# A second multiplication, by 1.0, in GpSimd's spreading of the later queries

## The chip, the cores and the metric

The kernel runs on one core of a Trainium2 chip. The metric is device time in microseconds (us). Before the change the median of three runs is 476.04 us (475.17 to 476.60). The engines are named as the profile names them: PE (TensorE, matrix products; PEld is its loading of weights), DVE (VectorE), ACT (ScalarE), POOL (GpSimd) and SP (SyncE, which issues the transfers).

## The reference

The program is one transformer block on 16 sequences of 256 tokens with 128 features: attention with 16 heads of 8 features, then a mixture of 8 experts (2 per token, with a capacity) and 2 shared experts. The conditioning vector gives each sequence a scale and shift before either part and a gate behind it.

```
h = layernorm(x) * (1 + ca) + sa
Q, K, V = heads(h Wq), heads(h Wk), heads(h Wv);  Q, K = rope(Q), rope(K)
attn = softmax(causal(Q K^T / sqrt(8)))
x = x + ga * (attn V) Wo
h = layernorm(x) * (1 + cb) + sb
top 2 of softmax(h gate_w^T), renormalised, dropped beyond the capacity
x = x + gb * (sum over experts of weight * down(silu(gate h) * up h) + shared experts)
```

## The kernel before, in words

The program is written engine by engine: each engine has a list of stages, sorted by due times in the tables `ONCE`, `ATTENTION` and `FEED`, and runs them strictly in that order; semaphores tie the engines together. The change touches no table and no wait.

Attention runs over 16 sequences b, one every 15 us or so, from about 47 us of the span to about 285 us. For one sequence PE multiplies queries by keys twice: once for row maxima (L1216, reduced on DVE at L974), and once more, with the negative maxima carried along as additional rows, for the exponentials (L1250 and L1254, exponentials on ACT at L757). The second time the first 128 queries and all else that involves the first 128 keys go through L1250 (rounds 0 to 7). The last four rounds (8 to 11, L1254) take the later 128 queries against the later 128 keys. There four heads stand in one 104-row operand, so the queries must be spread: for each of four heads g, a copy of the later queries with every row that belongs to another head set to zero. This is `q_late`, [104, 4, 4, 128]; the copy for head g is q_all times the column `own[:, g]`, which holds ones and zeros. ACT makes the copies 0 and 1 (`late_by_act`, L767), POOL the copies 2 and 3 (`late_by_pool`, L572): 104 rows of 512 numbers each, 16 sequences, 32 instructions on POOL. `q_late` has two buffers. PE waits for both of POOL's copies (semaphore `late_odd`) before round 8.

Behind the two copies POOL's list has, for a typical sequence: the residual sum `x1` (L626), the variance and its power for a later layernorm (L525, L527), and then for the causal mask six `mask` stages (L619, an affine select over the exponentials: four of 128x512, two of 128x1024), with the rope sum `add` (L606) and the low part `lo` (L612) between them. PE's products with the values (L1270) wait for the masks.

While the last sequences of attention run, the first groups of the expert part begin: POOL raises e to the power of the logits (`rexp`, L646) and counts the tokens of each expert (`cum`, L655); DVE picks the two experts (L1048 to L1058); a layernorm on POOL and ACT (L525 to L640, L833) precedes the next group's transposition on PE (L1308). L640, in that layernorm, is the one place where POOL already runs a `tensor_scalar` with two multiplications, by -1.0 and by 1.0. From about 287 us on the experts have the chip for themselves and `late_by_pool` does not occur any more.

Of the kernel before, what the change touches and what calls it, by code (L numbers as in the profile page):

```python
# [10 lines left out]
ALU = mybir.AluOpType  # L11
# [14 lines left out]
KM = KS + 2 * NG  # L26
# [180 lines left out]
def block_kernel(nc, x, wqkv, wo, gate_w, wgu, wd, c, wmod, rope, out):  # L207
# [3 lines left out]
    with ExitStack() as ctx:  # L211
        def sb(name, shape, dt=F32):
            return ctx.enter_context(nc.sbuf_tensor(name, shape, dt))
# [4 lines left out]
        def sem(name):  # L218
            return ctx.enter_context(nc.semaphore(name))
# [56 lines left out]
        own = sb("own", [P, NG])  # L276
# [87 lines left out]
        own_steps, own_made, late_even, late_odd = sem("own_steps"), sem("own_made"), sem("late_even"), sem("late_odd")  # L364
# [148 lines left out]
        def _(pool):  # L513
# [51 lines left out]
            def late_by_pool(b, g2):  # L565
                pool.wait_ge(max_put, 16 * NA * (b + 1))
                pool.wait_ge(q_loaded[b % NQ], 16 * 3 * (b // NQ + 1))
                if b == 0:
                    pool.wait_ge(own_made, 1)
                if b >= NL:  # L570
                    pool.wait_ge(exp_scores, NR * (b - NL + 1))
                g.tensor_scalar(q_late[b % NL][0:KM, :, g2, :], q_all[b % NQ][0:KM, :, P:S].bitcast(F32),  # L572
                                own[0:KM, g2:g2 + 1], None, ALU.mult).then_inc(late_odd, 1)

            def ones_v(_, n):
                pool.wait_ge(v_clear[n], 1)
# [82 lines left out]
            def weigh(i, k):  # L659
                if k == NSH:  # L660
# [6 lines left out]

            run("pool", {"w_low": w_low, "mask_rows": mask_rows, "ones_rows": ones_rows, "clear_late": clear_late, "own_rows": own_rows,
                         "late_pool": late_by_pool, "ones_v": ones_v,
                         "feed_constants": feed_constants, "rstd": rstd_of, "add": add, "lo": lo, "mask": mask, "x1": x1,  # L670
                         "rstd2": rstd2_of, "rexp": rexp, "cum": cum, "weigh": weigh}, {("rstd", 0)})
# [755 lines left out]
```

## Time and profile before

| | |
|---|---|
| median of 3 runs | 476.04 us (475.17 to 476.60) |
| the profiled execution's own time | 474.54 us |
| its span in the trace | 472.8 us |
| PE busy | 444.7 us, 94% of the span |
| DVE busy | 388.3 us, 82% |
| POOL busy | 375.1 us, 79% |
| ACT busy | 307.9 us, 65% |
| chain that ended last | PE 82%, DVE 11%, ACT 2%, POOL 1%, issue 3% |

The span is the time from the first to the last instruction in the trace; 1.74 us of the profiled execution lie outside it. Matmuls overlap in PE's pipeline, so a busy PE need not be at its peak; for this kernel the useful reading is where PE stands idle, and what ended the idle time.

### The profile page before, as it was taken

How to read it: one execution, taken by the hardware profiler on the slowest of the kernel's cores; microseconds unless marked ns; L12 is line 12 of the kernel's file. 1: busy time of each engine (PE TensorE's matmuls, PEld its weight loads, DVE VectorE, ACT ScalarE, POOL GpSimd, SP SyncE). 2: the span in 40 equal slices, each digit the busy share in tenths (PEclk: the TensorE clock that was granted, in tenths of full speed). 3: DMA queues.
4: the chain of work that ended last, by engine and by line, in shares of the span. 5: the costliest groups of instructions: out<-in, count | busy, mean ns of one | idle time of the engine just before them, and what ended most of it. 6: DMA issues, size and time to landing. Idle time of an engine off the chain costs nothing.

```text
span 472.8 us, 9588 instructions
## 1 busy us (share of the span) xinstructions
PE 444.7 (94%) x3120; PEld 327.6 (69%) x3150; DVE 388.3 (82%) x839; ACT 307.9 (65%) x586; POOL 375.1 (79%) x409
## 2 busy tenths in 40 slices
PE   3488999999999999999999789999999999999996
PEld 3455677666766677667766467878787868787885
DVE  5668988898988988889876829889797979798865
ACT  8452777776877777777778774747475656465453
POOL 4743888888888787887787879998998888888664
PEclk9999999999999999999999999999999999999999
DMA  7557334333532333333340040404032133240410
GB/s 206 158 153 202 102 120 126 103 107 108 153 113 90 121 96 122 109 99 95 105 132 22 3 180 1 179 3 179 0 126 100 70 133 115 89 177 25 156 70 22
DMA packets 37130, 50.48 MB, mean 107 GB/s; under 512 B 5208, under 2 KB 29816, under 8 KB 36056
## 3 DMA queue, kind: packets, MB, share of 16 engines
q1 hardware_dynamic: 35624, 47.37, 30.8%
q10 hardware_dynamic: 1456, 2.49, 1.8%
q8 instruction: 25, 0.41, 0.3%
q14 instruction: 25, 0.20, 0.1%
HBM read 38.30 MB, written 10.63 MB: 103 GB/s over the span
## 4 chain that ended last, share of the span: by engine, by line
PE 82%; DVE 11%; issue 3%; ACT 2%; POOL 1%; DMA 1%; SPq 0%; DVEq 0%; POOLq 0%; ACTq 0%
PE ps_b L1369 11%; PE ps_s L1216 10%; PE ps_o L1270 9%; PE ps_s L1163 8%; PE ps_s L1165 8%; PE ps_s L1164 8%; PE ps_s L1250 5%; PE ps_s L1214 5%; DVE mx L974 3%; PE ps_s L1254 3%; PE ps_a L1314 1%; PE ps_t L1283 1%; DVE xn L889 1%; PE ps_b L1186 1%; PE ps_b L1163 1%
## 5 line engine op out<-in xcount | busy, mean ns | idle before, releaser
L974 DVE TENSOR_REDUCE mx<-ps_s 128x2 f32<-128x512 f32 (+1 forms) x192 | 125.7, 683 | 28.0 <-PE ps_s L1216 26.2
L757 ACT ACTIVATE probs<-ps_s 128x512 f32<-128x512 f32 x192 | 108.5, 594 | 45.8 <-PE ps_s L1250 26.9
L665 POOL TENSOR_TENSOR v_ones<-v_ones,k_apart 128x512 f32<-128x512 f32 x64 | 99.1, 1564 | 20.0 <-DVE v_ones L1105 13.4
L619 POOL TENSOR_SCALAR_AFFINE_SELECT probs<-probs 128x512 f32<-128x512 f32 (+1 forms) x96 | 75.1, 793 | 29.2 <-ACT probs L757 28.5
L1216 PE MATMUL ps_s<-k_apart,q_all 96*128 96x512 f32 x192 | 95.1, 515 | 1.0 <-DVE mx L974 0.5
L824 ACT ACTIVATE turned<-ps_s 128x512 f32<-128x512 f32 x80 | 47.1, 594 | 45.2 <-PE ps_s L1165 44.5
L1105 DVE TENSOR_TENSOR v_ones<-turned,ps_s 128x512 f32<-128x512 f32 x80 | 54.2, 680 | 23.4 <-ACT turned L824 8.6
L1124 DVE TENSOR_TENSOR q_late<-v_ones,q_late 128x512 fp32r<-128x512 f32 x64 | 60.5, 947 | 1.3 <-ACT q_late L848 0.8
L848 ACT ACTIVATE q_late<-v_ones 128x512 fp32r<-128x512 f32 x64 | 40.3, 630 | 27.2 <-POOL v_ones L665 25.9
L572 POOL TENSOR_SCALAR q_late<-q_all,own 104x512 fp32r<-104x512 f32 x32 | 50.2, 1578 | 4.2 <-DMA q_all<-mT 4.1
L1270 PE MATMUL ps_o<-probs,v_ones 128*32 128x128 f32 (+1 forms) x1024 | 51.6, 330 | 1.4 <-POOL probs L619 1.4
L1214 PE MATMUL ps_s<-mask_q,ident_b 128*128 128x256 bf16 (+1 forms) x162 | 49.3, 304 | 2.3 <-issue 1.3
L1369 PE MATMUL ps_b<-q_late,q_all 128*128 128x512 f32 (+1 forms) x192 | 50.9, 384 | 0.1
L1250 PE MATMUL ps_s<-q_all,k_apart 104*128 104x256 f32 x256 | 48.3, 291 | 0.4 <-DMA q_all<-mT 0.2
L646 POOL TENSOR_TENSOR ex<-euler,ldif 128x32 f32<-128x32 f32 x8 | 46.3, 5782 | 0.0
L1214 PEld LDWEIGHTS ps_s<-mask_q,ident_b 128*128 128x128 bf16 x192 | 18.5, 96 | 38.6 <-DVE mx L974 17.8
L1250 PEld LDWEIGHTS ps_s<-q_all,k_apart 104*128 104x128 f32 x256 | 40.6, 190 | 4.0 <-DMA q_all<-mT 0.9
L1369 PEld LDWEIGHTS ps_b<-q_late,q_all 128*128 128x128 f32 x192 | 35.5, 188 | 7.1 <-DVE q_late L1124 0.3
L1270 PEld LDWEIGHTS ps_o<-probs,v_ones 128*32 128x32 f32 x1024 | 26.4, 109 | 19.0 <-issue 8.6
L1216 PEld LDWEIGHTS ps_s<-k_apart,q_all 96*128 96x128 f32 x192 | 38.4, 200 | 1.0
L1163 PE MATMUL ps_s<-hilo,wgu_hi 128*128 128x512 f32 x80 | 33.3, 417 | 0.0
L1163 PE MATMUL ps_s<-gates_mid,wgu_hi 128*128 128x512 f32 x80 | 32.9, 412 | 0.0
(187 smaller groups left out, 952.4 us busy)
## 6 DMA issues: line engine op xcount, KB each, us to landing
k_apart<-comb_rows SPq DMA_DIRECT2D x8, 2048.0 KB, 7.1
qk_rows<-hilo SPq DMA_DIRECT2D x32, 256.0 KB, 2.3
k_apart<-qk_rows SPq DMA_DIRECT2D x188, 32.0 KB
q_all<-qk_rows SPq DMA_DIRECT2D x45, 128.0 KB, 2.9
k_late<-qk_rows SPq DMA_DIRECT2D x48, 64.0 KB, 2.0
out<-x_all SPq DMA_DIRECT2D x7, 256.0 KB, 2.5
wmod_sb<-in_wgu ACTq DMA_DIRECT2D x5, 256.0 KB, 3.1
q_all<-mT SPq DMA_DIRECT2D x64, 8.0 KB
```

What stands on the lines that cost most here:

```text
L619: g.affine_select(out=v, in_=v, compare_op=ALU.is_ge, fill=0.0, base=0, pattern=[[0, NA if u < NG else 2 * NA], [1, P]], channel_multiplie ...
L665: g.tensor_tensor(h, h, w.rearrange("i (t e p) -> i e t p", t=T, e=E)[:, k - NSH], ALU.mult).then_inc(hid_weighed, 1)
L757: s.activation(probs[u][:, 512 * half:512 * half + 512], ps_s[2 + r % 2][:, :], ACT.Exp, scale=SCALE).then_inc(exp_done, 1)
L974: v.reduce_max(mx[:, 1 if heads == 2 else 0, NG * a + head:NG * a + head + heads], ps_s[r % 2][:, :].rearrange("p (g q) -> p g q", g=heads ...
L1105: v.tensor_tensor(hid[(NX * i + k) % NH], silu[k % 2], ps_s[2 * (k % 2) + 1][:, :], ALU.mult).then_inc(hid_ready, 1)
L1124: v.tensor_tensor(hid_lo[n % NH], hid[(NX * i + k) % NH], hid_hi[n % NH].bitcast(F32), ALU.subtract).then_inc(hid_lo_done, 1)
L1163: mm(dst, w_hi, x_hi, start=True, stop=False)
L1214: mm(view[:, :, keys - P:keys], ident_b[:, :], mask_q[:, 0:heads, :], start=True, stop=False, skip_group_check=True)
L1216: mm(view[:, :, :], q_all[b % NQ][0:KS, a, P * t:P * t + P], k_apart[b % NQ][0:KS, a, head:head + heads, 0:keys], start=False, stop=True, ...
L1250: ins = mm(bank[:, S * m:S * m + S], k_apart[b % NQ][0:KM, a, g, 0:P], q_all[b % NQ][0:KM, a, :], start=m == 0, stop=m == 1, skip_group_ch ...
L1270: ins = mm(ps_o[W * a:W * a + W, row:row + w], v_ones[b % NV][:, t, NG * a + g, :], probs[NG + a // 2 if t else u][:, at:at + w], start=u ...
L1369: ins = mm((ps_b, ps_o)[j][:, 0:cols.stop - cols.start], w, part[:, cols], start=k == 0, stop=k == NX - 1 and m == 2, skip_group_check=True)
```

## The change

One instruction gets a second operation. `tensor_scalar` takes an input, a first scalar (here the column `own[:, g]`), a second scalar, and the two operations. Before, there was no second scalar and one multiplication. Now the second scalar is 1.0 and the second operation a multiplication too, so that the result is the same. The number of instructions on every engine, their order and their waits are the same.

```
-                                own[0:KM, g2:g2 + 1], None, ALU.mult).then_inc(late_odd, 1)
+                                own[0:KM, g2:g2 + 1], 1.0, ALU.mult, ALU.mult).then_inc(late_odd, 1)
```

## Rows read from the trace of the kernel before

**Rows 1.** Stretches: us, busy PE, PEld, DVE, ACT, POOL (instructions), PE clock, DMA.
```profile
62.00:257.00 195.00, 192.40 (x1785) 136.39 (x1800) 169.59 (x328) 144.84 (x292) 158.95 (x173) 1.00 0.35 107
107.00:137.00 30.00, 28.41 (x247) 20.10 (x254) 28.54 (x52) 22.34 (x46) 25.23 (x28) 1.00 0.38 118
257.00:272.00 15.00, 11.96 (x116) 7.78 (x117) 12.85 (x38) 11.30 (x21) 12.90 (x16) 1.00 0.02 4
272.00:287.00 15.00, 13.82 (x123) 9.61 (x122) 5.59 (x20) 10.69 (x21) 12.32 (x11) 1.00 0.37 142
```

**Rows 2.** POOL's groups by shape: line, form, count, busy us, mean ns, idle before.
```profile
L572 POOL TENSOR_SCALAR q_late<-q_all,own 104x512 fp32r<-104x512 f32 x32 | 50.2, 1578 | 4.2 <-DMA q_all<-mT 4.1
L619 POOL TENSOR_SCALAR_AFFINE_SELECT probs<-probs 128x512 f32<-128x512 f32 x64 | 40.1, 641 | 2.3 <-ACT probs L757 1.8
L612 POOL TENSOR_TENSOR hilo<-qk,hilo 128x512 fp32r<-128x512 f32 x16 | 20.5, 1279 | 3.0 <-ACT hilo L729 3.0
L557 POOL TENSOR_SCALAR_AFFINE_SELECT own_parts<-own_parts 128x4 f32<-128x4 f32 x1 | 0.2, 191 | 0.1
```

**Rows 3.** Single lines of POOL: count, shortest/median/longest ns.
```profile
L525 POOL TENSOR_SCALAR ve<-mv x24: 219/228/590, 4.4 to 410.1; 128x2 f32<-128x2 f32 x16, 128x4 f32<-128x4 f32 x8
L640 POOL TENSOR_SCALAR shift<-ve x8: 199/199/202, 247.5 to 412.1; 128x4 f32<-128x4 f32 x8
L572 POOL TENSOR_SCALAR q_late<-q_all,own x32: 1565/1572/1742, 47.1 to 273.6; 104x512 fp32r<-104x512 f32 x32
```

**Rows 4.** Timeline of one sequence, POOL, then PE; brackets: idle before, releaser.
```profile
149.42 1.09 POOL L619 TENSOR_SCALAR_AFFINE_SELECT probs<-probs 128x1024 f32<-128x1024 f32 x1 [1.35 <-ACT probs L757]
150.50 3.12 POOL L572 TENSOR_SCALAR q_late<-q_all,own 104x512 fp32r<-104x512 f32 x2
157.53 1.28 POOL L606 TENSOR_TENSOR qk<-turned 128x512 f32<-128x512 f32 x1 [1.00 <-DVE turned L966]
...
159.11 0.87 PE L1254 MATMUL ps_s<-q_late,k_late 104*128 104x512 f32 x2
```

**Rows 5.** Waits in total: what POOL's masks waited for.
```profile
POOL probs L619 <- ACT probs L757: 28.5, 29, 2.4
```

**Rows 6.** Timeline of POOL at the passage from attention to the experts.
```profile
253.64 3.13 POOL L572 TENSOR_SCALAR q_late<-q_all,own 104x512 fp32r<-104x512 f32 x2
256.74 0.73 POOL L626 TENSOR_TENSOR x_all<-wmod_sb,x_all 128x256 f32<-128x256 f32 x1
257.43 0.63 POOL L619 TENSOR_SCALAR_AFFINE_SELECT probs<-probs 128x512 f32<-128x512 f32 x1
258.03 5.46 POOL L646 TENSOR_TENSOR ex<-euler,ldif 128x32 f32<-128x32 f32 x1
263.46 4.08 POOL L619 TENSOR_SCALAR_AFFINE_SELECT probs<-probs 128x512 f32<-128x512 f32 x5
...
272.01 3.13 POOL L572 TENSOR_SCALAR q_late<-q_all,own 104x512 fp32r<-104x512 f32 x2
275.10 0.73 POOL L626 TENSOR_TENSOR x_all<-wmod_sb,x_all 128x256 f32<-128x256 f32 x1
275.79 2.41 POOL L619 TENSOR_SCALAR_AFFINE_SELECT probs<-probs 128x512 f32<-128x512 f32 x4
```

**Rows 7.** Timeline of DVE and ACT in the same stretch.
```profile
257.00 0.19 DVE L1030 TENSOR_TENSOR ldif<-ps_a,lmax 128x32 f32<-128x32 f32 x1
263.61 2.75 DVE L1050 TENSOR_TENSOR sel<-key,top 128x32 f32<-128x32 f32 x1
268.52 0.19 DVE L1058 TENSOR_TENSOR sel_b<-sel 128x32 bf16<-128x32 f32 x1
...
265.25 1.08 ACT L757 ACTIVATE probs<-ps_s 128x512 f32<-128x512 f32 x2 [1.50 <-PE ps_s L1254]
```

**Rows 8.** Timeline of PE in the same stretch: products that waited.
```profile
264.15 0.64 PE L1270 MATMUL ps_o<-probs,v_ones 128*32 128x256 f32 x8 [1.20 <-POOL probs L619]
266.68 0.74 PE L1250 MATMUL ps_s<-q_all,k_apart 104*128 104x256 f32 x4 [0.23 <-DMA q_all<-mT]
269.89 0.19 PE L1323 MATMUL ps_a<-sel_b,before_b 128*128 128x32 bf16 x1 [1.22 <-POOL past L655]
273.77 0.66 PE L1308 MATMUL ps_a<-ident,gates_ends 128*128 128x128 f32 x4 [1.14 <-ACT gates_ends L833]
278.25 1.07 PE L1270 MATMUL ps_o<-probs,v_ones 128*32 128x256 f32 x16
```

## The prediction

> **What bounds the kernel now.** I read the page's shares first: PE is busy for 94% of the span and makes up 82% of the chain that ended last, POOL 1% of it. Then I cut the span into stretches, because the changed instruction occurs only between 47 and 275 us. The reader is to see there that from 62 to 257 us PE stands idle for 195.00 - 192.40 = 2.60 us in all, 1.59 us of it between 107 and 137 us [rows 1]. From 257 to 287 us it is idle for 3.04 + 1.18 = 4.22 us [rows 1]. So a cheaper instruction on POOL can give back at most about 6.8 us, and most of that sits in the 30 us in which attention passes into the experts. After that the instruction is gone. POOL was busy for 158.95 of the 195 us, 12.2 of every 15 [rows 1]: it has room, but not much.
>
> Next I read what POOL does behind the two copies of a typical sequence. The pair ends at 153.62 us and PE takes the copies at 159.11 us, 5.5 us later [rows 4]. POOL itself then waits: 1.00 us for DVE before the next sum, 1.35 us for ACT before a mask [rows 4], 28.5 us over all masks for ACT's exponentials [rows 5].
>
> **What the instruction costs now, and then.** One multiplication over 104x512 takes 1578 ns in the mean, with 1565 shortest and 1572 in the middle [rows 2, 3]: it is the instruction's own pace, hardly lengthened by neighbours. That is odd for an operation with one input: the affine select, also one input, does 128x512 in 641 ns, and even a subtraction with two inputs and the same fp32r output takes 1279 ns [rows 2]. So neither size nor output type explains 1578.
>
> The trace has one line with the new form, on a tiny tile. L640, two multiplications on 128x4, takes 199 ns, always; L525, one operation on 128x2 or 128x4, takes 219 at the shortest and 228 in the middle [rows 3]. The form with two operations is thus not dearer at the start but 20 to 29 ns cheaper, and it stands beside the affine select's 191 ns on 128x4 [rows 2]. A different path through POOL's code for the two forms is my reading. Four numbers per row say nothing on the pace per number, so I bound it. Lower end: the affine select's pace, 641 ns. Upper end: the present pace paid for each multiplication, 199 + 2 x (1578 - 228) = 2.9 us. I take 0.64 us, since in the fixed part the new form is nearest to the affine select's row; 1.28 us, the two-input pace, would give the same kernel time but for some 0.3 us.
>
> The Trainium skill speaks against this choice: "GPSIMD Engine Reference", section 7, gives a chain of dependent fp32 operations 4 cycles per element, and two multiplications in a row are such a chain. An estimate by that figure, 512 x 8 / 1.2 GHz + 0.2, is 3.6 us per instruction; a time paid for each number is weighed as rival D. The same page, section 3.1, has bodies of up to two operations bound by the port at about one cycle per element, an estimate of 0.64 us; the 1578 ns of the single multiplication agree with neither.
>
> **The sum.** At 0.64 us POOL is freed of 32 x (1.578 - 0.64) = 30 us, 1.87 us per pair.
>
> In the thirteen sequences between 62 and 257 us nothing of it reaches the end, but for contention: PE leaves 2.60 us in 195, and POOL's gain turns into longer waits for ACT and DVE, as at 157.53 [rows 4, 5]. If that cover were gone (a POOL without waits), POOL's time would count in full. I take 0.2 us for it.
>
> In the passage POOL is late. The pair at 253.64 would end 1.87 us sooner, at 254.90; the residual sum (0.69 from start to start) and the first mask (0.60) would end at 256.2 [rows 6]. The power L646 then waits for DVE's difference, which ends at 257.19 [rows 7]: it starts at 257.2 instead of 258.03, 0.83 us sooner, and 1.04 us of the gain are lost in that wait. Behind it stand five masks, back to back for 4.08 us [rows 6]. PE waited 1.20 us for the first of these [rows 8]; that falls to about 0.4, but PE's next step waits for a transfer (0.23 us at 266.68 [rows 8]) that was started before and gives the 0.83 back. What counts is the chain on DVE: `sel` starts at 263.61 and lasts 2.75 us, against 0.19 for `sel_b`, as many numbers, until POOL's fourth mask has ended (263.46 + 3 x 0.64 + 1.09 = 266.5) [rows 6, 7]. With the masks 0.83 us sooner, DVE gets through 0.8 us sooner, since the fifth mask waits for the exponential that ends at 266.33 [rows 7]. `sel_b`, the count on POOL, PE's wait of 1.22 us, the layernorm and PE's wait of 1.14 us at 273.77 all follow from it [rows 7, 8]: 0.8 us off the end, once.
>
> The trace's behaviour at `sel` is what the Trainium skill's "SBUF — State Buffer", section "Who interferes with whom", states: a DVE instruction with two SBUF inputs waits for a GpSimd instruction that reads SBUF. By its full exclusion the copies themselves would hold DVE up for 1.57 us each; the trace shows no such wait beside them that I can single out.
>
> The last pair, at 272.01, frees the four masks that end at 278.20 [rows 6]; PE begins the products on them at 278.25 without idle time before it [rows 8], so no gain there. After 287 us nothing changes but the shift.
>
> Sum: 0.8 + 0.2 = 1.0 us. Against the profiled execution 474.54 - 1.0 = 473.5; the median of the runs lies 1.50 us above that execution, so the prediction is 476.04 - 1.0 = 475.0 us. That is less than 0.3% (1.43 us), about what a measurement of this kernel tells from no change.
>
> **The rivals.**
>
> A is the forecast: a fast instruction, of which little arrives: 475.0.
>
> B: the fast instruction, and DVE gains as well. For it: the 1.59 us of PE's idleness between 107 and 137 us [rows 1], where DVE is busy 28.54 of 30 us, and 13 pairs x 1.87 = 24 us fewer of the 159 us for which POOL is busy from 62 to 257 us. Against it: PE's other stretches have no idle time to give, and a faster copy is as dense on the memory as a mask, beside which `sel` stood. If the idle time of 107 to 137 us goes beside A's gain: 475.0 - 1.6 = 473.4.
>
> C: the second multiplication costs and gains nothing, 1.58 us stays: 476.0. For it: nothing forces the code to have two paths, and the 20 ns of rows 3 may come from addition against multiplication.
>
> D, the other side: the multiplication by 1.0 is paid for each number. Its place is the passage first. At 2.0 us per instruction (0.43 more) the pair at 253.64 delays the power and with it `sel` and the layernorm by 0.85 us; the pair at 272.01 delays the masks by another 0.85, and PE, which had 0.05 us to spare at 278.25 [rows 8], waits: 476.04 + 0.85 + 0.8 = 477.7. The sequences before still hide it (12.2 + 0.85 = 13.1 of 15). From about 2.5 us on they don't: at 2.9 us POOL needs 12.2 + 2.65 = 14.9 of 15 us and can't take back any wait for ACT, about 2.4 us per sequence in rows 4; with 0.8 us lost in each of 13 and 4 in the passage the time would be near 490. For it: it is one more operation; against it: the 199 ns of L640 [rows 3].
>
> **How the numbers follow.** A 0.38, of which 0.08 fall past the bound of 0.3% by scatter; B 0.28, of which 0.01 stays within; C 0.14, within; D 0.20, two thirds of it near 477.7 and a third toward 490, 0.02 of it within the bound. Faster: 0.08 + 0.27 = 0.35. Same: 0.30 + 0.01 + 0.14 + 0.02 = 0.47. Slower: 0.18. The likeliest, A, has its own range from 474.0 to 476.0. To hold 8 in 10 the range goes down to 472.8 (B) and up to 478.8 (D at 2.0 us); D toward 490 is left out with 0.07, and the outer parts of B and of the middle of D.
>
> **What would show it.** L572 near 640 ns, with POOL busy for some 345 us; L646's first start moved by 0.8 us, then waiting for DVE; `sel` shorter or sooner; PE's waits at L1323 and L1308 smaller; the masks' total wait for ACT grown from 28.5 us. L572 at 1578 would mean C, above 1.7 D. The prediction is wrong if PE's idle time between 62 and 257 us changes by more than a microsecond, in either direction.

## The result and the profile after

The changed kernel takes 473.59 us (median of 11 runs, 472.52 to 476.54) against 477.30 us (11 runs, 474.85 to 478.92) for the kernel before, measured beside it. The ratio, of the means, is 0.9939, with a 95% interval from 0.9917 to 0.9961: 1.9 to 4.0 us faster. A repeat, e0_all below, gave 0.9948 (0.9920 to 0.9977). The profiled execution takes 473.11 us with a span of 471.4 us, 1.4 us less than before.

POOL's groups by shape, in the same columns as [rows 2]:

```profile
L619 POOL TENSOR_SCALAR_AFFINE_SELECT probs<-probs 128x512 f32<-128x512 f32 x64 | 40.7, 642 | 14.1 <-ACT probs L757 13.4
...
L572 POOL TENSOR_SCALAR q_late<-q_all,own 104x512 fp32r<-104x512 f32 x32 | 24.7, 785 | 5.8 <-DMA q_all<-mT 4.5
```

The copy fell from 1578 to 785 ns in the mean, and its median to 700 ns:

```profile
L572 POOL TENSOR_SCALAR q_late<-q_all,own x32: 692/700/957, 47.5 to 271.1; 104x512 fp32r<-104x512 f32 x32
```

The mean lies above the median because ten of the copies, nine of them the second of their pair, take 0.93 to 0.96 us. DVE runs L952 beside them, a subtraction with two inputs in SBUF. Before the change L952 begins and ends within the first of the two copies, from 75.46 to 75.99 us in the first pair of lines; now it ends only behind the first copy, and the second copy is the longer for it:

```profile
75.46 0.53 DVE L952 TENSOR_TENSOR h_lo<-h1T,h_hi 128x256 fp32r<-128x256 f32 x1
74.87 3.14 POOL L572 TENSOR_SCALAR q_late<-q_all,own 104x512 fp32r<-104x512 f32 x2
...
75.75 0.65 DVE L952 TENSOR_TENSOR h_lo<-h1T,h_hi 128x256 fp32r<-128x256 f32 x1
75.28 0.70 POOL L572 TENSOR_SCALAR q_late<-q_all,own 104x512 fp32r<-104x512 f32 x1
75.95 0.94 POOL L572 TENSOR_SCALAR q_late<-q_all,own 104x512 fp32r<-104x512 f32 x1
```

POOL is busy for 350.6 us instead of 375.1. Most of what it won it waits: its masks for ACT 41.2 us instead of 28.5 [rows 5], its rope sum L606 for DVE 19.5 instead of 14.2.

```profile
POOL probs L619 <- ACT probs L757: 41.2, 39, 2.4
POOL qk L606 <- DVE turned L966: 19.5, 14, 3.2
```

The stretches, to be laid beside [rows 1]:

```profile
62.00:257.00 195.00, 193.17 (x1820) 136.70 (x1812) 169.74 (x330) 145.05 (x294) 139.35 (x174) 1.00 0.36 108
107.00:137.00 30.00, 28.86 (x256) 20.29 (x256) 28.04 (x52) 22.35 (x46) 22.33 (x28) 1.00 0.42 121
257.00:272.00 15.00, 12.39 (x119) 8.04 (x117) 12.12 (x40) 12.93 (x25) 13.43 (x17) 1.00 0.02 5
272.00:287.00 15.00, 14.75 (x127) 10.52 (x128) 6.20 (x19) 10.15 (x19) 10.62 (x9) 1.00 0.37 141
```

PE's idle time fell by 0.45 us between 107 and 137 us and by 1.36 us between 257 and 287 us. The timeline of POOL in the passage, for [rows 6]:

```profile
253.50 1.38 POOL L572 TENSOR_SCALAR q_late<-q_all,own 104x512 fp32r<-104x512 f32 x2
254.84 0.74 POOL L626 TENSOR_TENSOR x_all<-wmod_sb,x_all 128x256 f32<-128x256 f32 x1
255.52 0.65 POOL L619 TENSOR_SCALAR_AFFINE_SELECT probs<-probs 128x512 f32<-128x512 f32 x1
257.15 5.44 POOL L646 TENSOR_TENSOR ex<-euler,ldif 128x32 f32<-128x32 f32 x1 [0.98 <-DVE ldif L1030]
262.56 4.08 POOL L619 TENSOR_SCALAR_AFFINE_SELECT probs<-probs 128x512 f32<-128x512 f32 x5
```

And that of DVE, for [rows 7]:

```profile
256.87 0.19 DVE L1030 TENSOR_TENSOR ldif<-ps_a,lmax 128x32 f32<-128x32 f32 x1
263.49 0.33 DVE L1050 TENSOR_TENSOR sel<-key,top 128x32 f32<-128x32 f32 x1
263.86 0.56 DVE L1051 SCALAR_TENSOR_TENSOR rest<-sel,ldif 128x32 f32<-128x32 f32 x1
264.67 0.79 DVE L1053 TENSOR_TENSOR ge<-rest,rmax 128x32 f32<-128x32 f32 x1
265.94 0.74 DVE L1056 TENSOR_TENSOR sel<-key,top 128x32 f32<-128x32 f32 x1
266.94 0.19 DVE L1058 TENSOR_TENSOR sel_b<-sel 128x32 bf16<-128x32 f32 x1
```

The power now waits 0.98 us for DVE and starts sooner, as predicted. But the masks still stand back to back for 4.08 us, and `sel` lasts 0.33 us where it lasted 2.75: DVE now waits for one mask at a time, in these four instructions of 0.33 to 0.79 us, and `sel_b` starts 10.07 us behind `ldif` instead of 11.51. Beyond 0.19 us each the four make DVE wait 1.65 us. Before, two of them waited 3.11 us, `sel` and L1053, which took 0.74 us. The difference, 1.45 us, is to 0.01 us what `sel_b` gained.

### The profile page after: what moved, and what is told of

Same layout as the page of the kernel before. It is cut to its first block, busy times and chain, and to the rows that moved or that the text cites. A ratio compares the mean times of both kernels' runs of the same rounds, so it can differ in the third digit from the quotient of the medians.

```text
span 471.4 us, 9618 instructions
## 1 busy us (share of the span) xinstructions
PE 445.8 (95%) x3150; PEld 327.7 (70%) x3150; DVE 387.0 (82%) x839; ACT 308.0 (65%) x586; POOL 350.6 (74%) x409
## 4 chain that ended last, share of the span: by engine, by line
PE 80%; DVE 9%; issue 3%; SPq 3%; DMA 2%; POOL 2%; ACT 2%; DVEq 0%; POOLq 0%; ACTq 0%
PE ps_b L1369 11%; PE ps_o L1270 9%; PE ps_s L1163 8%; PE ps_s L1164 8%; PE ps_s L1165 8%; PE ps_s L1216 7%; PE ps_s L1214 6%; PE ps_s L1250 5%; PE ps_s L1254 3%; DVE mx L974 2%; DVE xn L889 1%; PE ps_a L1314 1%; PE ps_t L1283 1%; PE ps_t L1298 1%; PE ps_b L1163 1%
## 5 line engine op out<-in xcount | busy, mean ns | idle before, releaser
L619 POOL TENSOR_SCALAR_AFFINE_SELECT probs<-probs 128x512 f32<-128x512 f32 (+1 forms) x96 | 75.7, 794 | 42.2 <-ACT probs L757 41.2
L1214 PE MATMUL ps_s<-mask_q,ident_b 128*128 128x256 bf16 (+1 forms) x192 | 61.0, 318 | 2.4 <-DVE mx L974 1.0
L606 POOL TENSOR_TENSOR qk<-turned 128x512 f32<-128x512 f32 x16 | 20.5, 1282 | 19.5 <-DVE turned L966 19.5
```

The costliest lines, as they stand in the source:

```text
L619: g.affine_select(out=v, in_=v, compare_op=ALU.is_ge, fill=0.0, base=0, pattern=[[0, NA if u < NG else 2 * NA], [1, P]], channel_multiplie ...
L1214: mm(view[:, :, keys - P:keys], ident_b[:, :], mask_q[:, 0:heads, :], start=True, stop=False, skip_group_check=True)
```

## The experiments

Times of whole runs scatter by several microseconds here, and the traces say where. By the time that sequence 2 reaches its late products (PE, L1254), the profiled executions stand between 83.3 and 88.3 us: the kernel before at 83.5, and e11_old_one, whose instructions are the same up to there, at 88.3. The spread is there at the first late products already (53.5 to 58.1 us). So each trace is also read by stretches, from one sequence's first late product to another's. The two stretches that changed stand in the table, with the start of the power and of `sel_b` behind the start of `ldif`, and the length of `sel` (us, one execution of each kernel):

| kernel | sequences 5 to 7 | 14 to 15 | power | `sel` | `sel_b` |
|---|---|---|---|---|---|
| before | 30.27 | 16.03 | 1.03 | 2.75 | 11.51 |
| changed | 29.85 | 14.61 | 0.27 | 0.33 | 10.07 |
| e0_all | 29.73 | 14.62 | 0.28 | 0.33 | 10.07 |
| e1_last | 30.28 | 14.59 | 0.28 | 0.33 | 10.07 |
| e2_rest | 29.73 | 16.03 | 1.03 | 2.74 | 11.51 |
| e3_b14 | 30.28 | 14.59 | 0.28 | 0.33 | 10.07 |
| e8_two | 29.70 | 14.93 | 0.62 | 0.54 | 10.38 |
| e9_four | 29.71 | 14.83 | 0.95 | 0.19 | 9.52 |
| e13_phase | 29.74 | 14.61 | 1.05 | 0.19 | 9.41 |
| e11_old_one | 30.27 | 14.74 | 1.20 | 0.19 | 9.56 |
| e12_old_two | 30.21 | 14.88 | 1.36 | 0.19 | 9.71 |
| e7_raise | 29.70 | 15.53 | 2.09 | 0.19 | 8.80 |

**Which of the 32 instructions matter.** e0_all is the changed kernel. The others choose by sequence:

```
-   own[0:KM, g2:g2 + 1], None, ALU.mult)
+   own[0:KM, g2:g2 + 1], *((1.0, ALU.mult, ALU.mult) if b >= B - 2 else (None, ALU.mult)))     # e1_last
+   ... if b < B - 2 else ...                                                                   # e2_rest
+   ... if b == B - 2 else ...                                                                  # e3_b14
```

> The changed kernel again, as the measure for the other three on the same chip. Theory P (the passage from attention to the experts, 250 to 290 us, gives all): its profile is 1.4 us shorter than that of the kernel before (474.54 to 473.11), and the runs should be shorter by about the same, 1.0 to 2.0 us. Theory W (the wider one: DVE and POOL collide less in all 16 sequences, which one profiled execution of the kernel before happened to miss): 2.5 to 3.5 us.

> Two multiplications only for the last two sequences (4 of 32 instructions); the other 28 keep one. Theory P: the full gain, within 0.4 us of the changed kernel, the count on POOL some 1.4 us sooner than before. Theory W: half of the gain or less, 1 to 1.5 us.

> Two multiplications for the first 14 sequences (28 of 32 instructions), one for the last two: POOL is freed of some 22 us where PE leaves no idle time. Theory P: no gain, within 0.4 us of the kernel before. Theory W: 1.5 us or more.

> Two multiplications for sequence 14 alone, the pair that stands ahead of the first power (2 of 32 instructions). Theory P in its narrow form, as predicted (this pair alone delays the masks and the choice of experts): the same as with the last two sequences, 1.2 to 1.6 us in the profile. If the last pair (272 us) carries a share too, 0.5 us or more is missing here.

Measured: e0_all 473.03 us, ratio 0.9948 (0.9920 to 0.9977); e1_last 474.54, 0.9990 (0.9968 to 1.0012); e2_rest 474.85, 0.9991 (0.9964 to 1.0017); e3_b14 474.46, 0.9976 (0.9952 to 0.9999); before 475.68. The medians of e1_last and e2_rest lie 1.1 and 0.8 us below the kernel before, but their intervals hold no change, and that of e3_b14 just excludes it; the runs alone don't divide the gain. The traces do. The two instructions of sequence 14 give the passage's 1.44 us whole, the last pair adds nothing, and the first 14 sequences give 0.54 us between sequences 5 and 7 and nothing elsewhere up to sequence 14. So neither theory is right as put: the gain is 1.4 in the passage and 0.4 to 0.6 at one place ahead of it. The second place is line L981 on DVE, the negation of the maxima. In the kernel before:

```profile
128.49 0.71 DVE L981 TENSOR_SCALAR neg_mx<-mx 128x32 fp32r<-128x32 f32 x1
```

In the changed one:

```profile
128.79 0.18 DVE L981 TENSOR_SCALAR neg_mx<-mx 128x32 fp32r<-128x32 f32 x1
```

POOL beside it, in the kernel before:

```profile
126.67 1.23 POOL L619 TENSOR_SCALAR_AFFINE_SELECT probs<-probs 128x512 f32<-128x512 f32 x2
127.87 1.29 POOL L606 TENSOR_TENSOR qk<-turned 128x512 f32<-128x512 f32 x1
```

And in the changed one:

```profile
125.36 1.23 POOL L619 TENSOR_SCALAR_AFFINE_SELECT probs<-probs 128x512 f32<-128x512 f32 x2
127.57 1.29 POOL L606 TENSOR_TENSOR qk<-turned 128x512 f32<-128x512 f32 x1 [0.98 <-DVE turned L966]
```

With the late copies POOL reached the sum L606 late and was still in it, until 129.16, when DVE came to negate the maxima. With the early ones POOL waits for DVE's input instead, and the sum is over at 128.86. PE's turning of these maxima waited before and no longer does:

```profile
130.22 0.38 PE L1227 MATMUL ps_t<-ident,neg_mx 128*32 128x128 f32 x2 [0.51 <-DVE neg_mx L983]
...
130.03 0.38 PE L1227 MATMUL ps_t<-ident,neg_mx 128*32 128x128 f32 x2
```

All five kernels of the table whose copies there have one operation take 30.21 to 30.28 us for this stretch, and the seven whose copies have two take 29.70 to 29.85.

**What the second operation does to the instruction.** e5_forms runs single instructions on an idle POOL behind the kernel's last work, on the same 104 rows:

```
+   for cols in (P, P // 4):    # 512 numbers, then 128
+     for form in ((col, None, ALU.mult), (col, 1.0, ALU.mult, ALU.mult), (col, 0.0, ALU.mult, ALU.add),
+                  (1.0, None, ALU.mult), (1.0, 1.0, ALU.mult, ALU.mult), (0.0, None, ALU.add), (col, None, ALU.mult)):
+         for _ in range(2): link(g.tensor_scalar(dst[:, :, 0:cols], src[:, :, 0:cols], *form))
```

> The changed kernel, and behind its last work 28 single instructions on an otherwise idle POOL, each waited for: 104x512 and 104x128 numbers in seven forms (column once; column, then 1.0; column, then plus 0.0; 1.0 once; 1.0, then 1.0; plus 0.0 once; column once again). Its total time has no meaning. Theory F (any second operation takes another, faster path): every form with two operations takes 0.64 to 0.70 us at 512, near 0.3 at 128, every form with one operation 1.55 to 1.6 and near 0.55, with a column or a fixed number alike. Theory K (the column is what is slow, and the second multiplication repairs only that): 1.0 once is as fast as the form with two. Theory M (multiplication twice alone is fast): multiply, then add, stays near 1.6.

The timeline, at 512 numbers in the order of the first six forms, then at 128 the column once, the column and 1.0, 1.0 once, 1.0 twice:

```profile
469.65 1.58 POOL L682 TENSOR_SCALAR k_late<-k_late,own 104x512 fp32r<-104x512 f32 x1 [3.98 <-DVE x_all L1124]
472.98 0.70 POOL L682 TENSOR_SCALAR k_late<-k_late,own 104x512 fp32r<-104x512 f32 x1
474.56 0.69 POOL L682 TENSOR_SCALAR k_late<-k_late,own 104x512 fp32r<-104x512 f32 x1
476.13 1.49 POOL L682 TENSOR_SCALAR k_late<-k_late 104x512 fp32r<-104x512 f32 x1
479.27 0.62 POOL L682 TENSOR_SCALAR k_late<-k_late 104x512 fp32r<-104x512 f32 x1
480.67 1.51 POOL L682 TENSOR_SCALAR k_late<-k_late 104x512 fp32r<-104x512 f32 x1
...
487.18 0.60 POOL L682 TENSOR_SCALAR k_late<-k_late,own 104x128 fp32r<-104x128 f32 x1
488.57 0.37 POOL L682 TENSOR_SCALAR k_late<-k_late,own 104x128 fp32r<-104x128 f32 x1
490.42 0.53 POOL L682 TENSOR_SCALAR k_late<-k_late 104x128 fp32r<-104x128 f32 x1
491.65 0.30 POOL L682 TENSOR_SCALAR k_late<-k_late 104x128 fp32r<-104x128 f32 x1
```

Theory F holds for the forms tried. From 128 to 512 numbers one operation costs (1.58 - 0.60) / 384 = 2.6 ns per number, two operations (0.70 - 0.37) / 384 = 0.86 ns, whether the second is a multiplication or an addition. The column adds some 0.08 us in either form. The kernel's own durations for the form, 692 and 1565 ns at the shortest, are these.

**Is the passage's gain the freed time?** e8_two and e9_four put small fills ahead of the first power of the changed kernel and so give back some of POOL's earliness:

```
+   for _ in range(2 if i == 0 else 0):     # 4 in e9_four
+       link(g.memset(own_parts[:, :, :], 1.0))
    g.tensor_tensor(ex[:, :, :], euler[:, :, :], ldif[:, :, :], ALU.pow)
```

> The changed kernel with two small fills (128x16) on POOL ahead of the first power alone, which should start some 0.3 to 0.4 us later against DVE. As predicted (DVE is let in when the masks end, and each of them counts in full): the choice of experts ends 0.3 to 0.4 us later and the passage is that much longer. Theory Q (DVE is let in after one mask or after four, by how they fall against each other): the instruction sel lasts either 0.33 us, and the passage loses 0 to 0.2 us, or about 2.75 us, and it loses all 1.4.

> The same with four fills: the power starts 0.6 to 0.8 us later, nearly where it started before the change (0.84 us behind the end of DVE's difference, against 0.09 with the change). As predicted, the passage gives back 0.6 to 0.8 us. Theory Q: sel lasts 2.75 us again, and all of the passage's 1.4 us is lost although the copies are still fast.

One run each: 474.16 and 475.45 us; the stretch from sequence 14 to 15 takes 14.93 and 14.83. With the power 0.35 us later 0.32 us is lost, as predicted; with 0.68 us later only 0.22. So the chain on DVE doesn't follow the masks one to one. That left the converse: the same fills in the kernel before, one in e11_old_one and two in e12_old_two, which make POOL later still.

> The kernel before (one multiplication) with one small fill on POOL ahead of the first power: more work at the place that was late, so the masks stand some 0.2 us later against DVE. As predicted (the chain follows the masks): the passage becomes 0.2 us longer. Theory Q (DVE is let in or kept out by how its instructions fall against the masks): sel no longer lasts 2.75 us, the two experts are chosen sooner, and the old kernel's passage gets shorter by 0.3 to 1.2 us although POOL has more to do.

> The same with two fills, 0.35 to 0.4 us. As predicted: 0.35 to 0.4 us longer. Theory Q: again not 2.75 us for sel, the passage 0 to 1 us shorter than in the kernel before; if sel lasts 2.75 us here as well, its long wait hangs on the old kernel's full POOL and not on the exact time.

One run each: 478.26 us, in an execution that stands 4.8 us behind the kernel before at sequence 2 already, and 473.51 us. The stretch takes 14.74 and 14.88 us instead of 16.03. One fill of 0.11 us, more work for POOL at the place where it is late, gives the old kernel 1.29 of the 1.42 us that the change gives there, in this one execution. DVE in e12_old_two, where L1052 is the line of `sel`:

```profile
257.55 0.19 DVE L1032 TENSOR_TENSOR ldif<-ps_a,lmax 128x32 f32<-128x32 f32 x1
263.72 0.19 DVE L1052 TENSOR_TENSOR sel<-key,top 128x32 f32<-128x32 f32 x1
267.26 0.19 DVE L1060 TENSOR_TENSOR sel_b<-sel 128x32 bf16<-128x32 f32 x1
```

Its masks stand back to back for 4.07 us too, later than in the kernel before. The prediction's account (DVE gets through as soon as the masks are over) is refuted by this. e13_phase then tried to bring the long wait back in the changed kernel, with three fills and a small select ahead of the power:

> The changed kernel, fast copies and all, with the first power put off by three fills and a small select so that it starts near 1.03 us behind the start of DVE's difference: where it stood in the kernel before (0.27 with the change, 0.62 and 0.95 with two and four fills, 1.20 in the old kernel with one fill; sel was kept waiting 2.75 us at 1.03 alone). Theory Q in its sharp form: sel lasts 2.75 us again and the passage loses 1.2 to 1.5 us against the changed kernel, all it had gained; the runs come to 474.3 to 475.5. If 1.03 has to be met more closely than this can: sel short, the passage 0.1 to 0.5 us behind the changed kernel, runs of 473 to 474. If the freed time of POOL were the cause, the loss were the delay itself, 0.8 us.

Measured 473.67 us, ratio 0.9948 (0.9924 to 0.9971), and the stretch takes 14.61 us: `sel` is short, and nothing was lost. Theory Q in its sharp form (1.03 us and no other) isn't confirmed; the power started at 1.05.

What separates the two rows with 2.75 us from all others is that POOL there had no pause from the copies through the power to the masks: in before and e2_rest the power starts on the heels of a mask. In every other kernel POOL has stood still just ahead of the power, for DVE or for a fill's end, or, in e7_raise, for 2.19 us ahead of the mask in front of the power. The exact moment is the less likely cause. In the kernel before `sel` starts 0.15 us behind the first of the five masks; in e8_two it starts 0.14 us behind it and waits for that mask alone:

```profile
263.62 0.64 POOL L619 TENSOR_SCALAR_AFFINE_SELECT probs<-probs 128x512 f32<-128x512 f32 x1
263.76 0.54 DVE L1052 TENSOR_TENSOR sel<-key,top 128x32 f32<-128x32 f32 x1
```

The next experiment, e10_twice, bears on this too, though it was made for another question. Its copies of sequence 14 have one operation, as in the kernel before, but POOL comes early and waits 0.79 us for `ldif` ahead of the power: the power starts at 0.28, `sel` lasts 0.33 us, and the stretch from sequence 14 to 15 takes 14.61 us. Elsewhere in it stands a third long wait, in the negation of the maxima (there L984):

```profile
246.82 1.91 DVE L984 TENSOR_SCALAR neg_mx<-mx 128x32 fp32r<-128x32 f32 x1
...
244.01 1.57 POOL L575 TENSOR_SCALAR q_late<-q_all,own 104x512 fp32r<-104x512 f32 x1
245.54 0.74 POOL L629 TENSOR_TENSOR x_all<-wmod_sb,x_all 128x256 f32<-128x256 f32 x1
246.23 1.23 POOL L622 TENSOR_SCALAR_AFFINE_SELECT probs<-probs 128x512 f32<-128x512 f32 x2
247.43 1.26 POOL L609 TENSOR_TENSOR qk<-turned 128x512 f32<-128x512 f32 x1
```

DVE stands there through the ends of three POOL instructions, and POOL's last pause, of 0.09 us, lies 2.81 us back, ahead of a copy with one operation. The three long waits thus have in common that POOL ran from such a copy up to them without a pause. That alone isn't enough: at 116.55 us of the same execution, under the same condition, L984 waited for one end and took 0.30 us. What lets DVE in is not shown, and the long wait in the passage could not be brought back with fast copies.

**The far end of the slower side.** e10_twice makes each copy of the first 14 sequences twice with one multiplication:

```
+   if b < B - 2:
+       link(g.tensor_scalar(q_late..., q_all..., own[0:KM, g2:g2 + 1], None, ALU.mult))
    g.tensor_scalar(q_late..., q_all..., own[0:KM, g2:g2 + 1], None, ALU.mult).then_inc(late_odd, 1)
```

> The kernel before with each copy of the first 14 sequences made twice with one multiplication, the second waiting for the first: some 3.25 us per copy, as the far end of rival D had it (2.9), at the place where it said POOL would be full. As predicted: POOL needs 12.2 + 3.3 = 15.5 us of every 15, the sequences from 2 to 13 take 0.5 to 1.2 us longer each, 6 to 14 us in all. If the copies' lead of 5.5 us over PE hides them all the same: under 2 us.

```profile
62.00:257.00 195.00, 182.41 (x1704) 126.99 (x1700) 158.78 (x315) 133.11 (x271) 186.58 (x185) 1.00 0.35 105
```

One run: 492.82 us, 17 more. POOL is busy for 14.4 of every 15 us, and PE is idle for 12.6 us in the stretch; from sequence 2 to 14 each takes 1.44 us longer, more than the 0.5 to 1.2 expected. With e2_rest it brackets POOL's room in attention: 1.6 us less per sequence gains 0.5 us in all, 3.3 us more costs 17.

**A version between.** e7_raise moves the power behind one more mask by its due time (-3.9 to -2.0 for the first group):

> The changed kernel with the first power moved behind the mask that PE waits for first (one place later in POOL's order), to see whether a better version lies here. PE's wait of 0.4 to 0.8 us at the products with the values should vanish, the other masks stand 0.5 us later. If PE's products bound the passage: 0.3 us faster than the changed kernel. If the chain over DVE's choice does, as I hold: within 0.5 us of the changed kernel, by how DVE falls against the masks, 472 to 474 us.

474.18 us, ratio 0.9968 (0.9944 to 0.9991); the passage takes 0.9 us longer than with the change, though `sel_b` comes sooner than anywhere. No version tried is shown to beat the changed kernel.

## Why the prediction was right or wrong, point by point

The range held the time and the direction was right, though the kernel before, measured again, took 1.26 us more than the 476.04 us that the prediction started from; the forecast of less than 0.3% was not. The runs say 0.4 to 0.8%. That the time still lies in the range is owed to its lower part, which stood there for rival B; most of the gain came another way than the sum had it, and in that the range was lucky.

- The instruction: 0.64 us taken, 0.70 measured in the middle and 0.785 in the mean. That a second operation makes the instruction faster is shown by e5_forms; the different path through POOL's code, by which the prediction explained it, is not seen in a trace. The step from 20 ns at the start to the pace per number had no row behind it, as the prediction says itself, and came out partly by luck. The Trainium skill's rule of 4 cycles for each step of a dependent chain ("GPSIMD Engine Reference", section 7), weighed there against it, does not describe this instruction: 0.86 ns per number is about one cycle of the page's 1.2 GHz. Its section 3.1, one cycle per element for bodies of up to two operations, agrees with the two-operation form and not with one operation at 2.6 ns.
- Attention, 0.2 us: mis-sized. It gave 0.42 to 0.57, at one place, where POOL came out of the way of one instruction on DVE. It is not sure to stay: in e13_phase the stretch from sequence 7 to 8 takes 15.31 us, where the changed kernel takes 14.83. The statement that POOL's gain turns into waits for ACT and DVE holds for the rest (41.2 and 19.5 us). PE's idle time between 62 and 257 us fell from 2.60 to 1.83 us, within the microsecond that the prediction allowed.
- The power 0.83 us sooner, waiting for `ldif`: right. It moved from 1.03 to 0.27 us behind the start of `ldif`, and waits 0.98 us, where 1.04 were worked out. That PE would give its first gain back to the transfer is right too: that wait grew from 0.23 [rows 8] to 1.00 us:

```profile
263.25 0.64 PE L1270 MATMUL ps_o<-probs,v_ones 128*32 128x256 f32 x8 [0.42 <-POOL probs L619]
266.55 0.74 PE L1250 MATMUL ps_s<-q_all,k_apart 104*128 104x256 f32 x4 [1.00 <-DMA q_all<-mT]
272.22 0.66 PE L1308 MATMUL ps_a<-ident,gates_ends 128*128 128x128 f32 x4 [1.16 <-ACT gates_ends L833]
```

- The step that failed: "With the masks 0.83 us sooner, DVE gets through 0.8 us sooner". It took for granted that DVE would still stand through four masks. `sel_b` came 1.44 us sooner behind `ldif`, because DVE's long wait went away, not because it ended sooner. e11_old_one and e12_old_two show that 1.15 to 1.29 us of it are to be had with POOL later than before. Why the long wait went away stays open.
- The last pair, no gain: right (e3_b14 equals e1_last).
- The sum: 1.0 us predicted, 1.4 + 0.4 = 1.8 us by the two stretches, 2.0 in e0_all, in traces. The runs give 2.9 (1.9 to 4.0) and 2.5 (1.1 to 3.8) us. Their intervals reach the traces' sum in their lower part; whether the rest is scatter of the unchanged beginning is not shown.
- Rivals: B, that DVE gains as well, is nearer to what happened than the forecast. It named the place between 107 and 137 us, at 1.6 us, where PE's idle time fell by 0.45. What it held against itself, that a faster copy stands in DVE's way as a mask does, is seen at L952 beside the copies, at 0.13 us for each. C is refuted. D is refuted for the change itself; its account of a full POOL (near 490 us at 2.9 us per copy) is borne out by e10_twice, where 492.8 us were measured with each copy made twice.
- The prediction saw no wait of DVE for a whole copy, and none was there: before the change L952 ran to its end within a copy, mostly in 0.52 to 0.53 us of the copy's 1.58, at the most in 1.04.

## What to carry to other kernels

On POOL a `tensor_scalar` with one operation on fp32 numbers is worth trying with a neutral second one wherever its time is seen. Freed time on an engine with room is worth little by its sum; look for the single places where it stood in another engine's way, and don't count on the price of such a collision: it is what one trace happened to catch. Before a gain is credited to freed time, add a little work at the same place: here that gained almost as much.

## What the runs showed of the hardware that was not expected

- A `tensor_scalar` with one operation costs POOL 2.6 ns per number and 0.27 us at the start, one with two costs 0.86 ns and 0.26, for the same bytes (estimates from the 0.60, 1.58, 0.37 and 0.70 us of e5_forms).
- Copies with two operations hold up DVE more than those with one did: L952, 0.39 us at its shortest, takes 0.53 us within a one-operation copy of 1.58 us, and 0.65 us beside two-operation copies of 0.70 us, the second of which then takes 0.94.
- A DVE instruction of 0.19 us with two inputs in SBUF stood for 2.75 us through the ends of four POOL instructions, in two executions to within 3 ns, and through at most one in the ten other kernels of the table. The Trainium skill ("SBUF — State Buffer", section "Who interferes with whom") has the loser wait for the other's whole instruction; the long wait is four of them.
- The profiled executions differ by up to 4.5 us at the first late products, whatever was changed; e11_old_one's 478.26 us is that.
